# Reordered products, masks and late routing steps in the expert tiles of an attention and expert kernel

## The diff under test

Six things are moved; no product is added or removed.

- In station 0 of tiles 1 to 7, all four `down` products of the tile before stand ahead of the delta products, where two of them stood.
- `mask_y` is cut in two: its first product goes ahead of `part_lo` of station 0, its second stays behind it. `sum_y` goes from GpSimd to VectorE, and `y_lo_of` from behind the second `part_lo` to ahead of it.
- In station 2 the statistics of the first two token groups of the tile before go ahead of `part_lo`.
- The steps of the late set go from stations 3 and 5 of tile 0 and 1 and 3 of tile 1 to station 5 of tile 0 and stations 1, 3 and 5 of tile 1. The exponents go from the end of tile 0 to station 1 of tile 1, and a small Silu behind them loads that table again.
- In tile 0 the first half of the base of station 1 stands between the last turn of x1 and the delta products, and the last logits behind the delta products.
- The store of the normalised outputs of tile 0 is issued ahead of the late set's masks and weights.

```diff
--- before.py
+++ after.py
@@ -1247,11 +1247,10 @@
                     load_x1t(n + 1)
                     load_masks(n + 1, 1 - p)
                 load_res(n)
+                store(n - 1)
                 if second:
                     store_masks(sp_, late, keep.masks_dram)
                     store_weights(sp_, late, keep.weight_dram)
-                store(n - 1)
-                if second:
                     sp_.wait_ge(late.masks_stored, 16)
                     sp_.wait_ge(late.weight_stored, 16 * 2)
 
@@ -1280,15 +1279,9 @@
                 pool.tensor_tensor(z_delta[:, p, 0, LO, :], product_z[:, 1, :], z_delta[:, p, 0, HI, :].bitcast(F32),
                                    ALU.subtract).then_inc(z_up_delta_lo, 1)
 
-            def sum_y(n):
-                pool.wait_ge(y_read, 2 * n + 2)
-                pool.tensor_tensor(y_masked[:, 0, :], y_masked[:, 1, :], y_masked[:, 0, :], ALU.subtract).then_inc(y_summed, 1)
-
             def group(n, p):
                 first = isinstance(n, int) and n == 0
                 last = isinstance(n, int) and n == NG2 - 1
-                if not first:
-                    sum_y(n - 1)
                 if not last:
                     second_mask(n + 1, 1 - p)
                 if not first:
@@ -1316,7 +1309,7 @@
                 product(pe, z_bank[:, :], lambda a, c: w[:, a, c, :],
                         lambda a, c: x1t[p][:, a, c, :], range(DC)).then_inc(z_done, 1)
 
-            def base(n, p, j):
+            def base(n, p, j, halves=(0, 1)):
                 u = HC * n + j
                 need(pe, gate_done, 2 * u - 2)
 
@@ -1324,23 +1317,21 @@
                     if j == 0:
                         pe.wait_ge(pool_lo, 2)
                         pe.wait_ge(early.weight_staged, 1)
-                    if j == 4:
-                        pe.wait_ge(late.step, 3)
                     if j == HC - 1:
                         pe.wait_ge(pool_lo, 4)
                 if isinstance(n, int) and n == 1:
                     if j == 0:
+                        pe.wait_ge(late.step, 3)
+                    if j == 2:
                         pe.wait_ge(late.step, 4)
-                    if j == 2:
+                    if j == 4:
                         pe.wait_ge(late.weight_ready, 1)
-                    if j == 4:
-                        pe.wait_ge(late.masks_staged, 1)
-                        pe.wait_ge(late.weight_staged, 1)
                 cols = slice(j * P, (j + 1) * P)
                 if j == HC - 1:
                     product(pe, pair[j % 2][0][:, :], lambda a, c: up_sb[:, a, c, cols],
                             lambda a, c: x1t[p][:, a, c, :], range(DC), stop=False)
-                for k, (w, wb) in enumerate(((up_sb, up_b_sb), (gt_sb, gt_b_sb))):
+                for k in halves:
+                    w, wb = ((up_sb, up_b_sb), (gt_sb, gt_b_sb))[k]
                     bank_ = pair[j % 2][0 if j == HC - 1 else k]
                     if j < HC - 1:
                         product(pe, bank_[:, :], lambda a, c: w[:, a, c, cols],
@@ -1349,7 +1340,8 @@
                         pe.wait_ge(z_lo, 2 * n + k + 1)
                     last = product(pe, bank_[:, :], lambda a, c: wb[:, a, cols],
                                    lambda a, c: z_first[:, p, k, a, :], (0,), start=False)
-                last.then_inc(base_done, 1)
+                if 1 in halves:
+                    last.then_inc(base_done, 1)
 
             def n_is_last(n):
                 return isinstance(n, int) and n == NG2 - 1
@@ -1416,20 +1408,20 @@
                 last = n_is_last(n)
                 for j in range(HC):
                     u = HC * n + j
-                    base(n, p, j)
+                    base(n, p, j, (1,) if first and j == 1 else (0, 1))
                     if first and j == 0:
                         keep.last_x1_turn()
-                        keep.last_logits()
-                    if first and j == 3:
+                        base(n, p, 1, (0,))
+                    if first and j == HC - 1:
                         pe.wait_ge(gate_done, 2 * u)
                         turn_max(pe, late, pair[0][0], ident)
-                    if first and j == HC - 1:
+                    if second and j == 1:
                         pe.wait_ge(gate_done, 2 * u)
                         spread_max(pe, late, pair[0][0], ones)
-                    if second and j == 1:
+                    if second and j == 3:
                         pe.wait_ge(gate_done, 2 * u)
                         spread_sum(pe, late, pair[0][0], ones)
-                    if second and j == 3:
+                    if second and j == HC - 1:
                         pe.wait_ge(gate_done, 2 * u)
                         turn_masks(pe, late, pair[0][0], mask_tok, ident_bf)
                         turn_weight(pe, late, pair[0][1], ident)
@@ -1441,15 +1433,20 @@
                         down_low_rank(*before)
                         if j == 1 and not first:
                             fold(n - 1)
-                        ahead = 0 if j == 1 else HALF
+                        ahead = (TT2, 0)[j] if j < 2 else HALF
                         if ahead:
                             down(*before, 0, ahead)
                         delta(n, p, j)
-                        down(*before, ahead, TT2)
+                        if ahead < TT2:
+                            down(*before, ahead, TT2)
                     if j == 0 and first:
                         delta(n, p, j)
+                        keep.last_logits()
                     if j == HC - 2 and not last:
                         low_rank_in(n + 1, 1 - p, 1)
+                if second:
+                    pe.wait_ge(late.masks_staged, 1)
+                    pe.wait_ge(late.weight_staged, 1)
 
             each_group(pe, group)
             down_low_rank(NG2 - 1, HC - 1)
@@ -1489,6 +1486,10 @@
                 act.activation(parts[j % 2][rows, k, HI, :], (gated, mixed_sb)[k][rows, 0, :],
                                ACT.Copy).then_inc(part_hi, 1)
 
+            def late_exponents(n, j):
+
+                return isinstance(n, int) and n == 1 and j == 1
+
             def y_hi_of(n):
                 act.wait_ge(y_summed, n + 1)
                 need(act, fold_done, TT2 * n)
@@ -1515,11 +1516,13 @@
                         z_hi_of(n + 1, 1 - p, 0, 1)
                         z_hi_of(n + 1, 1 - p, 1, 1)
                     silu(n, j, 1)
-                    part_hi_of(n, j, 1)
                     if j == 0 and not first:
                         y_hi_of(n - 1)
-                    if first and j == HC - 1:
+                    if late_exponents(n, j):
                         exponents(act, late)
+                    part_hi_of(n, j, 1)
+                    if late_exponents(n, j):
+                        act.activation(late.stage_weight[:, 0:1], ident[0:2 * TPB, 0:1], ACT.Silu).then_inc(keep.table, 1)
 
             act.activation(late.stage_weight[:, 0:1], ident[0:2 * TPB, 0:1], ACT.Silu).then_inc(keep.table, 1)
             for k in range(2):
@@ -1589,13 +1592,19 @@
                 lo_part(lo_place(j, k), (gated, mixed_sb)[k][rows, 0, :],
                         parts[j % 2][rows, k, HI, :]).then_inc(part_lo, 1)
 
-            def mask_y(n, p):
-
-                need(dve, y_lo, n)
-                for k in range(2):
-                    dve.wait_ge(y_done, 2 * n + k + 1)
-                    m = mask_delta[p] if k == 0 else mask_second[:, p, :]
-                    dve.tensor_tensor(y_masked[:, k, :], yb[k][:, :], m, ALU.mult).then_inc(y_read, 1)
+            def mask_y(n, p, k):
+
+                if k == 0:
+                    need(dve, y_lo, n)
+                else:
+                    dve.wait_ge(second_ready, n + 1)
+                dve.wait_ge(y_done, 2 * n + k + 1)
+                m = mask_delta[p] if k == 0 else mask_second[:, p, :]
+                dve.tensor_tensor(y_masked[:, k, :], yb[k][:, :], m, ALU.mult).then_inc(y_read, 1)
+
+            def sum_y(n):
+                dve.wait_ge(y_read, 2 * n + 2)
+                dve.tensor_tensor(y_masked[:, 0, :], y_masked[:, 1, :], y_masked[:, 0, :], ALU.subtract).then_inc(y_summed, 1)
 
             def y_lo_of(n):
                 dve.wait_ge(y_hi, n + 1)
@@ -1609,20 +1618,25 @@
                     dve.tensor_tensor(summed[:, t:t + HALF, :].rearrange("p t d -> p (t d)"), ob[t // HALF][:, :],
                                       x1_res[:, t:t + HALF, :].rearrange("p t d -> p (t d)"), ALU.add).then_inc(out_read, HALF)
 
-            def norm_stats(n, first=0, end=TT2):
+            def tile_stats(n, first, end):
                 dve.wait_ge(out_read, TT2 * n + end)
                 for t in range(first, end):
                     last = dve.bn_stats(stats[:, t, :], summed[:, t, :])
                 last.then_inc(stats_done, end - first)
+
+            def norm_stats(n, first=0, end=TT2, begin=None):
+
+                begin = first if begin is None else begin
```

(36 more changed lines are left out.)

## The program it belongs to

```python
topw, sel = jax.lax.top_k(gate_logits, TOP_K)
topw = jax.nn.softmax(topw.astype(jnp.float32), axis=1)   # over the tokens of a sequence
base_up, base_gate = xt @ w_up.T, xt @ w_gate.T
for e in range(NUM_EXPERTS):
    c = jnp.sum(jnp.where(sf == e, wf, 0.0), axis=1)
    lo_up = LORA_ALPHA * (xt @ up_A[e].T @ up_B[e].T)
    lo_gate = LORA_ALPHA * (xt @ gate_A[e].T @ gate_B[e].T)
    ch = c[:, None] * jax.nn.silu(base_up + lo_up) * (base_gate + lo_gate)
    mixed_h = mixed_h + ch
    lora_down = lora_down + LORA_ALPHA * (ch @ down_A[e].T @ down_B[e].T)
out = mixed_h @ w_down.T + lora_down
x = _layernorm(x + out)
```

## The kernel as it stood

| | before |
|---|---|
| median of three runs (lowest, highest) | 1196.96 us (1196.8, 1197.38) |
| profiled execution, its own time | 1193.88 us |
| its span in the trace | 1192.1 us |
| TensorE (PE) busy | 1158.5 us, 97% of the span |
| VectorE (DVE) busy | 858.5 us, 72% |
| ScalarE (ACT) busy | 621.6 us, 52% |
| GpSimd (POOL) busy | 75.3 us, 6% |
| chain that ended last, TensorE's share | 89% |

### Profiler output for the unedited kernel

The page is one execution under the profiler, slowest core; times in us unless marked ns, Lnnn a source line. Parts: engine busy times, 40 slices in busy tenths (PEclk is TensorE's granted clock), DMA queues, the critical chain, the costliest instruction groups (busy, mean ns, idle before and its releaser), DMA issues.

```text
span 1192.1 us, 24031 instructions
## 1 busy us (share of the span) xinstructions
PE 1158.5 (97%) x8272; PEld 1079.9 (91%) x8272; DVE 858.5 (72%) x2589; ACT 621.6 (52%) x1785; POOL 75.3 (6%) x87
## 2 busy tenths in 40 slices
PE   6999999999999999999999999999999999999995
PEld 6999999999999999999999999877888888888884
DVE  5786676766766766856766788777777777787776
ACT  5765655656656556566656658434333333333322
POOL 3000000000000000000000002200010011000000
PEclk9999999999999999999999999999999999999999
DMA  4131101001001001001001001302020121202001
GB/s 161 53 127 37 35 0 35 26 9 35 26 9 35 26 9 35 26 10 35 1 34 35 9 18 60 117 1 72 21 71 33 56 71 35 70 18 71 18 18 36
DMA packets 40256, 47.55 MB, mean 40 GB/s; under 512 B 2392, under 2 KB 31768, under 8 KB 40216
## 3 DMA queue, kind: packets, MB, share of 16 engines
q1 hardware_dynamic: 40216, 47.04, 12.6%
HBM read 34.15 MB, written 12.88 MB: 39 GB/s over the span
## 4 chain that ended last, share of the span: by engine, by line
PE 89%; DVE 6%; ACT 3%; issue 1%; DMA 0%; POOL 0%; DVEq 0%; POOLq 0%; SPq 0%; ACTq 0%
PE bank L96 73%; PE bank L605 9%; PE bank L620 5%; DVE raw L1574 1%; PE bank L667 1%; DVE raw L1566 1%; ACT wo_area L1489 1%; DVE wo_area L1534 1%; DVE raw L1583 1%; DVE raw L1598 1%; ACT raw L1479 1%; PE bank L659 1%; ACT attn_prob L760 0%; DMA raw<-wk 0%; DVE split_area L890 0%
## 5 line engine op out<-in xcount | busy, mean ns | idle before, releaser
L760 ACT ACTIVATE attn_prob<-attn_neg_s,attn_neg_max 128x128 f32<-128x128 f32 x512 | 198.8, 391 | 116.8 <-DVE attn_neg_max L915 116.8
L96 PE MATMUL bank<-x1t_in,split_area 128*128 128x256 f32 x1920 | 247.2, 284 | 9.3 <-DVE split_area L890 7.8
L96 PEld LDWEIGHTS bank<-x1t_in,split_area 128*128 128x128 f32 x1920 | 234.1, 190 | 9.9 <-issue 9.7
L96 PE MATMUL bank<-wo_area,attn_o_sb 128*128 128x256 f32 x1536 | 192.6, 282 | 0.0
L96 PEld LDWEIGHTS bank<-wo_area,attn_o_sb 128*128 128x128 f32 x1536 | 184.0, 189 | 0.2
L1489 ACT ACTIVATE wo_area<-raw 128x512 fp32r<-128x512 f32 (+1 forms) x96 | 60.7, 632 | 187.1 <-DVE raw L1583 117.7
L890 DVE TENSOR_TENSOR turned<-bank,turned 128x512 fp32r<-128x512 f32 x128 | 82.4, 686 | 99.5 <-ACT turned L746 99.4
L96 PE MATMUL bank<-wo_area,split_area 128*128 128x512 f32 x552 | 142.7, 392 | 3.4 <-DVE wo_area L1534 3.3
L746 ACT ACTIVATE turned<-bank 128x512 fp32r<-128x512 f32 x128 | 69.7, 595 | 128.4 <-PE bank L620 128.2
L605 PE MATMUL bank<-attn_kt,attn_q_sb 128*128 128x128 f32 x1024 | 125.0, 275 | 0.7 <-ACT attn_q_sb L768 0.7
L96 PEld LDWEIGHTS bank<-wo_area,split_area 128*128 128x128 f32 x552 | 101.1, 188 | 26.2 <-DVE wo_area L1534 6.8
(11 more groups left out here) (171 smaller groups left out, 1652.6 us busy)
## 6 DMA issues: line engine op xcount, KB each, us to landing
attn_xt_raw<-x_t SPq DMA_DIRECT2D x16, 256.0 KB, 2.8
attn_x_res<-x SPq DMA_DIRECT2D x16, 256.0 KB, 3.0
x_dram<-x_cur SPq DMA_DIRECT2D x16, 256.0 KB, 3.1
x1t_dram<-x1t_cur SPq DMA_DIRECT2D x16, 256.0 KB, 2.1
x1t_in<-x1t_dram SPq DMA_DIRECT2D x8, 512.0 KB, 6.9
ffn_x_res<-x_dram SPq DMA_DIRECT2D x8, 512.0 KB, 3.8
out<-ffn_summed SPq DMA_DIRECT2D x7, 512.0 KB, 2.8
raw<-wq SPq DMA_DIRECT2D x4, 512.0 KB, 8.3
```

What stands on the lines that cost most here:

```text
L96: last = eng.matmul(out, stationary(a, c), moving(b, c), start=start and m == 0, stop=stop and m == n - 1, skip_group_check=True)
L760: last = act.activation(out, src, ACT.Exp, bias=neg_max[:, n:n + 1], scale=-1.0, accum_out=row_sum[:, n:n + 1])
```

## A guess before measuring

The prediction took TensorE to bound the expert phase, losing time only where products wait for VectorE or ScalarE. It summed gains in the tiles, less a loss at the logits, to some 5.5 us less: 1191.5 us, range 1189.0 to 1195.0.

## On the chip

Run time went down by 0.84%.

| | before | after |
|---|---|---|
| median | 1196.88 us (1194.58 to 1197.38, four runs) | 1186.03 us (1184.94 to 1186.45, four runs) |
| ratio | | 0.9916, 95% interval 0.9902 to 0.993 |
| profiled execution | 1193.88 us | 1185.88 us |
| its span | 1192.1 us | 1184.1 us |

The kernel became 10.85 us faster; the interval allows 8.4 to 11.7 us. The two traces differ by 8.0 us in span. They also differ in the attention phase, which the change does not touch: a product of its last tile that starts at 749.17 us before starts at 750.14 us after, 0.97 us later. From that product on, the kernel after gains 8.97 us ((1192.1 - 749.17) - (1184.1 - 750.14)).

A forecast was written before the change was run, and what follows sets the result against it.

The forecast's parts named there:

- the sum of the terms: Whole kernel: gains in the tiles, less the loss at the logits, with an unchanged tail, make some 5.5 us less.
- Tiles 2 to 7: Breaks in stations 0 and 1 of these six tiles shrink: 0.65 to 0.9 us per tile, 4 to 5.4 us.
- two waits per tile: TensorE loses 0.24 us ahead of station 0's delta, 0.54 us ahead of station 1's second low-rank product, plus refills.
- The down products: Station 0: four down products, half of them moved ahead, cover the 0.24 us wait before the delta, so it goes.
- The sum from GpSimd to VectorE: Station 0: the added sum nearly cancels against the scale beside it, which falls from 1.29 to 0.69 us.
- Tile 1: The 1.46 us lost behind two table loads is hidden under the mix of station 1: about 1.4 us gained.
- Tile 0: First expert tile: about 1.3 us gained ahead of the late maxima, about 1 us lost through logits that end later.
- the turn of the maxima: Tile 0: the 1.61 us wait ahead of it goes, routing holds back the next delta, about 1.3 us gained.
- the late logits: Their 0.69 us wait goes, but they end after the delta, VectorE waits, station 0's low part is late: 1 us lost.
- The strongest way to slower: VectorE's sum costs eight tiles 0.7 us each, logits 2 us, hidden waits return: about 1200 us; over 0.2% slower, chance 0.05.

## Looking back

### Why the prediction was wrong

The main cause of the measured outcome: the first mask product of each tile's rank sums went out of VectorE's busy stretch in station 0 into a gap in which VectorE waited for ScalarE. TensorE's second low-rank product waits in station 1 for the end of that stretch, so each tile got 0.6 us shorter, out of 0.99 us (53.12 us before, 52.13 after). The kernel before with this one move took 1191.19 us against 1195.87. The changed kernel with this one move undone took 1190.39 us, where with the order of the down products or the place of the sum undone it took 1186.16 and 1186.46. That is 4.2 to 4.7 us, about half of the gain. Most of the rest, some 3.1 us, stays when all that repeats in the tiles is undone (1192.48 against 1195.61 us); it belongs to the late set and the order of tile 0, and how it divides among those moves is read from the traces alone, since none of them was undone by itself.

The direction and the place were right: TensorE bounds the kernel, and the time came from its waits on VectorE and ScalarE. The sum was too small. It said 1191.5 us, some 5.5 us less; measured are 1186.03 us and 10.85 us less, of which the traces show 8.97 us from the end of the attention phase on, by themselves past the fast end of the range (8 us less). The failed step is the sum of the terms. It put the statistics at nothing, and they are worth 1.52 us in tiles 2 to 7; it put tile 0 at 0.3 us, and 1.47 us were measured. And the terms that it names (4 to 5.4, 1.4 and 0.3 us) add up to 5.7 to 7.1 us, not to 5.5. Term by term:

- **Tiles 2 to 7: forecast 4 to 5.4 us, measured 5.86 us.** From the first low-rank product of tile 2 to that behind tile 7 the traces have 311.59 us (863.86 to 1175.45) before and 305.73 us (861.64 to 1167.37) after. The forecast saw two waits per tile, ahead of the delta products and ahead of the second low-rank product, and 0.65 to 0.9 us for both. With the statistics alone put back a tile still gained 0.70 us (53.12 - 52.42), so the size of that part held, though not its make-up, as the next two points show. Its reading that tiles 2 to 7 all lose at both places was too wide: in tiles 6 and 7 the delta row has no idle time, and the low-rank product waits 0.48 and 0.43 us. It overlooked a third wait, ahead of the delta products of station 3, behind the statistics of the tile before. With the statistics alone put back a tile is 0.29 us longer, tiles 2 to 7 take 307.25 us (861.18 to 1168.43) and the kernel took 1187.94 us. The waits' list doesn't name this wait: in the timeline before, the row of that delta has no idle time, but it starts 0.89 us after the group ahead of it, and its first three products take 0.96 us:

```profile
891.85 0.87 PE L96 MATMUL bank<-split_area,wo_area 128*128 128x256 f32 x6
892.74 0.96 PE L96 MATMUL bank<-ffn_z_delta,up_b_sb 128*128 128x512 f32 x3
```

In the kernel after it is 0.71 us, and 0.86 us for the three:

```profile
888.93 0.87 PE L96 MATMUL bank<-split_area,wo_area 128*128 128x256 f32 x6
889.64 0.86 PE L96 MATMUL bank<-ffn_z_delta,up_b_sb 128*128 128x512 f32 x3
```

- **The down products: the forecast said that the wait of 0.24 us ahead of the delta goes since they cover it, and counted that as gained.** The wait goes, but the order is worth nothing: with it alone put back the kernel took 1186.16 us and a tile 52.12 us, against 52.13. The end of VectorE's stretch is set by VectorE's own operations and not by the delta products, since the gate there starts right behind the mask product (865.50 and 866.11 us). The wait that is taken away ahead of that end comes back at it: 0.24 us ahead of the delta and none ahead of the second low-rank product with the order put back, none and 0.32 us in the kernel after.
- **The sum from GpSimd to VectorE: forecast to cancel nearly, and it does.** With the sum alone back on GpSimd the kernel took 1186.46 us, a tile 0.11 us more. The parts of a tile add up: 0.60 for the mask product, 0.29 for the statistics, 0.11 for the sum and 0.0 for the down products, 1.00 us, against 0.99 us between before and after. That leaves nothing for the parts of the sums, which moved too and were not put back alone.
- **Tile 1: forecast 1.4 us, measured 1.72 us** (from its first low-rank product to that of tile 2: 54.13 us before, 52.41 us after). The table loads cost nothing any more. The forecast left out this tile's own wait ahead of the low-rank product, 0.19 us and the refill, which also goes.
- **Tile 0: forecast 1.3 us gained at the turn of the maxima and 1 us lost by the late logits, 0.3 us in all; measured 1.47 us** (from the attention product at 749.17 and 750.14 us to the first low-rank product of tile 1, 60.56 us before and 59.09 after). The loss was real, but 0.62 us at the delta products of station 1 (16.63 us after the attention product before, 17.25 after). The gain at the turn was larger: 1.82 us by the delta products of station 3 (from 35.91 us to 34.71, and the 0.62 us made good), since routing held that delta back by only 0.2 us. A small matmul of the late set and its wait, some 0.4 us (800.24 to 801.32 us, 1.08 us from start to start where 0.68 is usual), went on into tile 1.
- **The starting point.** The forecast took its 5.5 us off a median of 1196.96 us, but its rows are from an execution 3 us faster than that. Among the eight executions with a trace it is the only one in which the granted TensorE clock did not fall in the attention phase (1.00 from 30 to 40 us, 0.83 in the others). Over the whole span its clock was 0.998, and most timed executions of the kernel before on the other two chips had 0.992. So these rows lack time that the median has. The 1.9 us between 8.97 and 10.85 us lie inside the interval of the measurement, and no cause is shown for them; on another chip the kernel before and the changed one with only the down products put back differ by 9.45 us (1195.61 - 1186.16).

The strongest way to slower, the sum on VectorE wholly on the path, did not come: the scale next to it got shorter by as much, since GpSimd no longer slowed it (1.29 us with the sum on GpSimd, 0.69 without).

### What to carry to other kernels

Where an engine waits at two places of one chain, ask what sets the end of the chain. Here taking away the earlier wait gained nothing, because another engine's own order set the later one, and one operation moved into that engine's gap gained 0.60 us, its length from start to start. Look for breaks in starts, not only in the idle times of a timeline: TensorE lost 0.29 us per tile in a row that shows no idle time. Each part of a change of many moves should be priced alone; here one of the moves in the tiles carried 0.60 of 0.99 us, and the first one named carried none.

### What the runs showed of the hardware

GpSimd slowed only one of the two VectorE operations that ran beside it. This is the timeline of GpSimd before, the sum of tile 2:

```profile
869.08 1.29 POOL L1285 TENSOR_TENSOR raw<-raw 128x512 f32<-128x512 f32 x1 [17.34 <-DVE raw L1598]
```

The gate of VectorE, one input of which is in PSUM, started at 868.92 us and took 0.68 us, as it does without GpSimd beside it (866.11 us in the kernel after); the scale behind it, with both inputs in SBUF, took 1.29 us instead of 0.69, and ended 0.55 us after GpSimd. The Trainium skill's page "SBUF — State Buffer", section "SBUF: two separate sides", says that a GpSimd operation that reads SBUF and a VectorE operation with two SBUF inputs exclude each other for whole instructions. The trace agrees in which operation it holds up; the 0.60 us is about the overlap that was left (870.37 - 869.63 = 0.74 us).

A table load took 1.28 us, and the first operation with the new table started 0.02 us after it (822.00 + 1.28, then 823.30). The Trainium skill's page "ScalarE: Activation LUTs", section "What ACT_TABLE_LOAD costs", gives 1283 ns and adds a drain of about 1380 ns per switch. The load agrees; of such a drain these rows show nothing.

The granted clock of TensorE fell in seven of the eight executions with a trace, all of the same attention code: from 30 to 40 us its mean was 0.83 in seven and 1.00 in that of the kernel before. These are the windows of the kernel after, then of the kernel before, for 36 to 42 us (length, busy times with counts of TensorE, its weight loads, VectorE, ScalarE and GpSimd, then the granted clock, DMA share and GB/s):

```profile
36.00:42.00 6.00, 6.00 (x40) 6.00 (x40) 4.92 (x23) 3.42 (x12) 0.00 (x0) 0.72 0.01 3
```

```profile
36.00:42.00 6.00, 6.00 (x53) 5.82 (x53) 4.96 (x24) 3.85 (x13) 0.00 (x0) 1.00 0.01 3
```

In both TensorE had just waited for VectorE, 2.50 us after and 2.39 us before the change; in the other six it was 2.39 to 2.43 us. The mean of 0.72 is a stretch partly at 1.2 GHz (0.50 of full speed, as from 38.0 to 38.5 us) and partly at 2.4 GHz; 13 matmuls fewer got done in it. From 1170 to 1180 us, where the last tile's sums are waited for, the clock was 0.62 to 0.83 in five of the eight and 0.99 or 1.00 in the other three. What decides it was not tried.
